# Cross-attention and a mixture-of-experts FFN: the output buffer two units deep, gathers issued between the scatter-adds, and the gate multiplication on ScalarE

**Profiler page.** One profiled execution on the slowest core, in us unless ns is written; L12 is line 12 of the kernel. 1 busy time (PEld: TensorE's weight loads), 2 busy tenths in 40 slices (PEclk: granted clock), 3 DMA queues, 4 the chain that ended last, 5 costly groups with the idle time before them and its releaser, 6 DMA issues. The chain is left out here.

```text
span 644.2 us, 10970 instructions
## 1 busy us (share of the span) xinstructions
PE 529.2 (82%) x3437; PEld 492.0 (76%) x3437; DVE 403.3 (63%) x991; ACT 202.6 (31%) x452; POOL 330.0 (51%) x365
## 2 busy tenths in 40 slices
PE   5976861749999979898899879996998699979970
PEld 3755740429999978898899779985998698979960
DVE  5688799835776575468545764567465856575410
ACT  1245461305343431244123422332332332323200
POOL 6156557025464466346735574546554656555322
PEclk9999785557999989897989898998999799999995
DMA  6245543302223332423242333233323331212221
GB/s 190 96 152 175 166 149 114 109 25 72 72 46 83 54 102 42 91 48 98 43 98 46 98 70 76 51 81 102 52 43 84 104 54 37 46 24 46 27 25 20
DMA packets 40076, 50.10 MB, mean 78 GB/s; under 512 B 4480, under 2 KB 35816, under 8 KB 40048
## 3 DMA queue, kind: packets, MB, share of 16 engines
q0 software_dynamic: 13232, 18.05, 17.2%
q1 hardware_dynamic: 22592, 27.38, 13.2%
q10 hardware_dynamic: 4224, 4.33, 2.0%
HBM read 32.14 MB, written 17.60 MB: 77 GB/s over the span
## 5 line engine op out<-in xcount | busy, mean ns | idle before, releaser
L521 POOL DMA_INDIRECT out_dram<-y_out,unit_token x72 | 116.3, 1615 | 191.6 <-DMA out_dram<-y_out,unit_token 147.4
L622 ACT ACTIVATE h_f<-bank,b1T 128x384 f32<-128x384 f32 (+1 forms) x192 | 107.4, 561 | 305.2 <-PE bank L1172 232.4
L1168 PE MATMUL bank<-in_hi,w_hi 128*128 128x384 f32 (+1 forms) x384 | 133.5, 348 | 42.0 <-ACT h_f L622 41.3
L1188 PE MATMUL bank<-w_hi,h_hi 128*128 128x256 f32 (+1 forms) x576 | 164.7, 286 | 0.5 <-DVE y_sum L976 0.5
L1189 PE MATMUL bank<-w_lo,h_hi 128*128 128x256 f32 (+1 forms) x576 | 162.2, 282 | 0.0
L1190 PE MATMUL bank<-w_hi,h_lo 128*128 128x256 f32 (+1 forms) x576 | 162.0, 281 | 0.0
L1169 PE MATMUL bank<-in_hi,w_lo 128*128 128x384 f32 (+1 forms) x384 | 131.5, 342 | 0.0
L1172 PE MATMUL bank<-in_lo,w_hi 128*128 128x384 f32 (+1 forms) x384 | 131.5, 342 | 0.0
L976 DVE TENSOR_TENSOR y_sum<-bank,b_wide 128x256 f32<-128x256 f32 (+1 forms) x72 | 30.1, 419 | 153.1 <-DMA out_dram<-y_out,unit_token 141.8
L1168 PEld LDWEIGHTS bank<-in_hi,w_hi 128*128 128x128 f32 x384 | 76.4, 199 | 46.0 <-ACT h_f L622 44.7
L1188 PEld LDWEIGHTS bank<-w_hi,h_hi 128*128 128x128 f32 (+1 forms) x576 | 105.6, 183 | 1.2 <-DVE y_sum L976 0.7
(11 more groups left out here) (168 smaller groups left out, 523.8 us busy)
## 6 DMA issues: line engine op xcount, KB each, us to landing
w_raw<-in_L_ffn_W_dram SPq DMA_DIRECT2D x16, 1024.0 KB, 5.4
rows_scratch<-rows ACTq DMA_DIRECT2D x8, 528.0 KB, 3.1
x_sb<-in_x_dram SPq DMA_DIRECT2D x16, 256.0 KB, 2.9
out_dram<-x SPq DMA_DIRECT2D x16, 256.0 KB, 3.0
gathered<-rows_scratch,unit_token POOLq DMA_INDIRECT x72, 2.8
out_dram<-y_out,unit_token POOLq DMA_INDIRECT x72, 3.9
b_wide<-in_L_ffn_b_dram SPq DMA_DIRECT2D x8, 128.0 KB, 3.1
wq_sb<-in_L_xattn_Wq_dram SPq DMA_DIRECT2D x1, 256.0 KB, 3.6
```

The source lines that it names most:

```text
L521: pool.indirect_dma_start(out[:, :], bass.IndirectOffsetOnAxis(ap=unit_token[0:n_rows, u, j:j + 1], axis=0), y_out[0:n_rows, j, :], None, ...
L622: act.activation(h_f32[:, chunk % 3, 0:N], ps_up[chunk % 3][:, 0:N], ACT.Gelu, bias=cols(b1T, HC * e + c, 1)).then_inc(gelu_made, 1)
L1168: pe.matmul(to, w1_hi[par][:, k, cut], hi, start=(k == 0), stop=False)
L1188: pe.matmul(to, hi, w2_hi[par][:, c, :], start=(c == 0), stop=False)
```

**Old kernel.**

| what | before |
|---|---|
| time, median of 3 runs | 641.57 us (639.41 to 643.0) |
| span of the profiled execution | 644.2 us |
| TensorE matmul busy | 529.2 us (82%) |
| VectorE busy | 403.3 us (63%) |
| GpSimd busy | 330.0 us (51%) |
| ScalarE busy | 202.6 us (31%) |
| scatter-add L521: busy, mean | 116.3 us in 72, 1615 ns |
| scatter-add L521: idle of GpSimd before it | 191.6 us, 147.4 of it until a scatter-add had landed |
| bias L976: idle of VectorE before it | 153.1 us, 141.8 of it until a scatter-add had landed |
| gate multiplication L978: busy, mean | 77.0 us in 72, 1069 ns |
| weights' low parts L464, L470: busy, mean | 80.5 us in 64, 1308 and 1276 ns |

**Reference program.**

```python
x = x + xattn(layernorm(x), ctx, Wq, bq, Wk, bk, Wv, bv)      # softmax attention over 64 keys
xf = layernorm(x).reshape(T, D)
gates = softmax(xf @ Wg.T)
topw, topi = top_k(gates, 2)
C = int(round(2 * T * 1.05 / 8))                  # rows of an expert beyond C are dropped
buf = the rows of xf that chose each expert       # (E, C, D)
h = gelu(einsum('ecd,edh->ech', buf, W1) + b1)    # exact gelu
y = einsum('ech,ehd->ecd', h, W2) + b2
x = x + sum over a token's experts of topw * y[its row]
```

**Patch.** The buffer `y_out` becomes two units deep. The gathers of unit u+3, which stood ahead of the low parts and the scatter-adds of unit u, are issued one behind each scatter-add of unit u; the copy of the token numbers stays ahead. The multiplication by the gate goes from VectorE to ScalarE, which waits for the scatter-adds of the unit two before. The write of zeros behind the output rows is cut into four DMAs.

```diff
-        y_out = sb("y_out", [P, UT, D])
+        y_out = sb("y_out", [P, 2, UT, D])
...
+        def landed(tiles):
+
+            return 16 * (tiles + CLEARS)
...
-            pool.dma_start(out[T:T + P, :], zeros[:, 0:D]).then_inc(y_added, 16)
+            for i in range(CLEARS):
+                part = slice(i * P // CLEARS, (i + 1) * P // CLEARS)
+                pool.dma_start(out[T + i * P // CLEARS:T + (i + 1) * P // CLEARS, :], zeros[part, 0:D]).then_inc(y_added, 16)
...
             def step3(it, u, last):
...
-                if not last or u + 3 < BODY:
-
-                    pool.wait_ge(turned, unit + 1)
-                    pool.wait_ge(gate_copied, unit + 1)
-                    gather(it, u + 3)
+                more = not last or u + 3 < BODY
+                if more:
+                    take_tokens(it, u + 3)
...
                     pool.wait_ge(y_ready, tile + 2)
 
-                    pool.wait_ge(y_added, 16 * (tile + 1))
+                    pool.wait_ge(y_added, landed(tile))
                     pool.sem_inc(pool_waits, 1)
                     pool.indirect_dma_start(
                         out[:, :], bass.IndirectOffsetOnAxis(ap=unit_token[0:n_rows, u, j:j + 1], axis=0),
-                        y_out[0:n_rows, j, :], None, compute_op=ALU.add,
+                        y_out[0:n_rows, u % 2, j, :], None, compute_op=ALU.add,
                     ).then_inc(y_added, 16)
+                    if more:
+
+                        if j == 0:
+                            pool.wait_ge(turned, unit + 1)
+                            pool.wait_ge(gate_copied, unit + 1)
+                        gather(it, u + 3, j)
...
         def _(act):
...
                 if not last or u + 2 < BODY:
                     input_high(it, u + 2)
 
+                act.wait_ge(y_added, landed(UT * (unit - 1)))
+                for j in range(UT):
+                    m, tile = tile_rows(u, j), UT * unit + j
+                    act.wait_ge(y_summed, tile + 2)
+                    act.sem_inc(act_waits, 1)
+                    act.activation(y_out[0:m, u % 2, j], y_sum[0:m, j], ACT.Copy, scale=gate_of[0:m, u % 3, j:j + 1]).then_inc(y_ready, 1)
...
         def _(dve):
...
-                dve.wait_ge(y_added, 16 * (UT * unit + 1))
+                dve.wait_ge(y_ready, UT * unit + 1)
                 for j in range(UT):
                     m, tile = tile_rows(u, j), UT * unit + j
                     dve.wait_ge(down_made, tile + 2)
                     dve.tensor_tensor(y_sum[0:m, j], ps_y[j][0:m, 0:D], b2_wide[0:m, par], ALU.add).then_inc(y_summed, 1)
-                    dve.wait_ge(y_summed, tile + 2)
-                    dve.tensor_scalar(y_out[0:m, j], y_sum[0:m, j], gate_of[0:m, u % 3, j:j + 1], None, ALU.mult).then_inc(y_ready, 1)
```

More of the change, by code:

```diff
@@ L66, in xattn_moe @@
     CHOICES = TOP_K * E
+    CLEARS = 4
     assert KD == 2 and PB == 4 and ST % UT == 0 and UE == 3 and KEYS == 64 and P < CD <= 2 * P and TILES % 2 == 0
@@ L390, in _ @@
             steps_of_part3(sp, step3)
-            sp.wait_ge(y_added, 16 * (UT * UNITS + 1))
+            sp.wait_ge(y_added, landed(UT * UNITS))
         @block.gpsimd
@@ L475, in _, with take_tokens, gather @@
             w2_low(0, 0)
-            def gather(it, u):
-                ring, index = u % 3, u % BODY
+            def take_tokens(it, u):
                 unit = BODY * it + u
[L482 to L490, removed]
+                pool.tensor_copy(unit_token[:, u % BODY], cols(slot_token, UT * unit, UT)).then_inc(unit_token_made, 1)
+            def gather(it, u, j):
+                ring, index, n_rows = u % 3, u % BODY, tile_rows(u, j)
+                if j == 0:
+                    pool.wait_ge(unit_token_made, BODY * it + u + 1)
+                    pool.sem_inc(pool_waits, 1)
+                pool.indirect_dma_start(
+                    gathered[0:n_rows, ring, j, :], None, rows_dram[:, :],
+                    bass.IndirectOffsetOnAxis(ap=unit_token[0:n_rows, index, j:j + 1], axis=0),
+                ).then_inc(rows_in[ring], 16)
             for ring in range(2):
@@ L498, in _ @@
             for u in range(3):
-                gather(0, u)
+                take_tokens(0, u)
+                for j in range(UT):
+                    gather(0, u, j)
             def step3(it, u, last):
@@ L532, in _ @@
             act.sem_inc(rows1_made, 1)
+            act.sem_inc(y_ready, 1)
             act.wait_ge(ctxT_copied, 2)
@@ L654, in _ @@
         def _(dve):
-            for begun in (y_summed, y_ready):
-                dve.sem_inc(begun, 1)
+            dve.sem_inc(y_summed, 1)
             dve.memset(zeros[:], 0.0).then_inc(zeroed, 1)
```

**Effect.** Run time went up by 5.3%.

| what | before | after |
|---|---|---|
| time, median of four runs | 641.4 us (639.41 to 643.0) | 675.82 us (673.23 to 681.56) |
| ratio to before, 95% interval | | 1.0533 (1.0465 to 1.0601) |
| span of the profiled execution | 644.2 us | 676.5 us |
| first scatter-add of unit 0 to that of unit 21 | 424.3 us | 455.7 us |
| VectorE busy, ScalarE busy | 403.3, 202.6 us | 356.9, 240.0 us |

The change made the kernel 5.3% slower. Nearly all of it lies in the 21 units that still have gathers to issue: 31.4 of the 32.3 us between the two spans. The attention part with the first unit is 2.5 us longer, and the end after unit 21 is 1.5 us shorter.

A forecast was written before the change was run, and what follows sets the result against it. The prediction took GpSimd to bound the kernel before and a new loop through the gathers after. Loop 420, weight load 12 and VectorE hold 7 gave 439 us for 21 units, 15 more: 656 us, shaded to 652, range 628 to 682.

The forecast's parts named there:

- GpSimd bound the kernel before: FFN stage before the change: GpSimd takes 20.2 us a unit, while TensorE needs 16.9 us.
- The loop's sum of 20.0 us, against 20.2 us a unit before: Scatter-adds 9.4, issue and gap 1.9, gather landing 2.8, transposes 0.9, 24 matmuls 3.2, bias to scatter-add 1.8 us.
- A weight load stretches one scatter-add, 1 us in 12 units: Weight load after a subtraction pass stretches a scatter-add by 2 us; say 1 us stays in 12 units.
- The pass over the weights holds VectorE's gate copy, 0.5 us in 14 units: The weights' subtraction pass may hold VectorE's gate copy, perhaps 0.5 us in 14 units, 7 us in the sum.
- TensorE's clock, left to the range: TensorE's short stall in each unit may lower its clock; no term in the sum, only the range stretched upward.
- 656 us shaded to 652, since part may overlap: Whole kernel: the sum gave 656 us, lowered to 652 us because part of the added terms may overlap.
- The forecast's strongest way to the other side: Gathers land before the transposes; GpSimd saves 2 to 3 us a unit, about 597 us; chance of faster 0.26.

**Why the prediction was right in its direction and too small in its size.**

The forecast was 652 us, 10 us above the kernel before; measured were 675.82 us, 34 us above it, inside the stated range of 628 to 682. The main cause is a loop that the new place of the gathers closes. Each of three gathers for the unit three ahead is issued behind one of the three scatter-adds of the current unit, and these follow each other at about 4.7 us because each must land first. TensorE transposes that gathered unit before it computes the next result, and the next scatter-adds wait for this result. One turn takes 20 us or more, so what the change saves on GpSimd and VectorE outside the turn does not come through. This is shown from three sides. With the gathers alone moved in the kernel before, it took 671.81 us, 26 us more. With the gathers alone put back in the changed kernel, it took 645.53 us, the same as the kernel before beside it (ratio 0.9993, 0.9963 to 1.0023). With the same interleaving but every gather one unit sooner, it took 590.2 us, ratio 0.9138.

- **GpSimd bound the kernel before.** Right: with the gate moved to ScalarE and the output buffer two deep but the gathers in their old place, the time did not change, though VectorE was relieved.
- **The loop's sum of 20.0 us, against 20.2 us a unit before.** Right, and in its parts too: in one undisturbed step of the changed kernel the transposes began 14.4 us after the first scatter-add (461.59 and 476.00 us), where the sum had 14.1, and the next unit's first scatter-add came 5.7 us later (481.72 us), where it had 5.9. The shortest steps are 20.1 us, and with the weight pass cut short and TensorE's wait filled with unread matmuls 19 of 21 steps have a mean of 20.1 us.
- **A weight load stretches one scatter-add, 1 us in 12 units.** Wrong, and nothing of it is there: from the first to the second scatter-add it is 4.5 to 4.8 us in all 21 units after, 6.7 us in such a unit before. The load starts when the pass ends, and in the changed kernel the first scatter-add comes over 4 us later (369.88 and 374.25 us in one unit), where before it followed at once. So 12 us of the sum fall away.
- **The pass over the weights holds VectorE's gate copy, 0.5 us in 14 units.** Too small where it acts, and the instruction was another: the pass held a subtraction of the hidden values for 5.86 us, and with it the bias behind it on VectorE. It costs about 1.8 us in a unit with the pass over W1 (21.92 us where nothing else disturbs, less 20.1), 11 us in the six such units; with the pass cut short these steps took 20.2 to 20.4 us. The Trainium skill's page SBUF — State Buffer, in "Who interferes with whom", says that a VectorE instruction with two inputs in SBUF contends with a GpSimd instruction that reads SBUF; the trace agrees with its 5.86 us, and this page of the Trainium skill would have pointed to the subtraction.
- **TensorE's clock, left to the range.** This is the step that failed: the sum priced the transposes and the next 24 matmuls at the full clock, though the stall that the same sum implied stands right ahead of them. After a wait of some 5 us they ran at 0.50, which is 1.2 GHz. It costs 1.9 us in each of the seven units with the pass over W2 (21.96 less 20.1), 1.6 us in two of the seven without a pass, and 1.2 and 1.5 us in two where the next expert begins, about 19 us in all; with the wait filled by unread matmuls the clock stayed at 1.00, and the units with the pass over W2 went to 20.23 us. The page TensorE: Matmul & The Clock Gate of the Trainium skill, in "HAM oscillation — how this bites in real kernels", tells of a kernel that falls back to the low clock at each wait for a DMA between two bursts of matmuls; the trace agrees, with 0.50 granted after such a wait.
- **656 us shaded to 652, since part may overlap.** The wrong way: the terms that were left out were larger than any overlap.

The 21 measured units split into 21 x 20.1 = 422 us, 11 for the held subtraction, 19 for the clock and 3 more in the two steps in which the program's loop jumps back, which gives 455 of the 455.7 us in the trace. The split is made from these same steps and so is no check of itself; the runs with the pass cut and the wait filled are. The prediction had 420, with 12 for the weight load, 7 for VectorE's hold and nothing for the clock. Its total for these units was 15 us above before, and the measured one is 31 us. The 12 us that the weight load was wrongly given made up for nearly half of the 26 us left out (19 for the clock, 4 for the hold, 3 at the jump back); that is luck.

The two additions do not simply subtract. With the pass cut alone, the kernel took 675.66 us (ratio 1.0463, against 1.0533 of the change): the seven steps to the next expert gave 15.5 us, and the other steps took 10.2 us back, most of it where the clock now fell in units in which it had stayed up; the first scatter-add came 4.2 us later, behind the extra instructions ahead. With the wait filled alone it took 667.71 us, and with both 658.66 us, still above the kernel before. The loop itself has to be opened.

The forecast's strongest way to the other side was that the gathers land in time for the transposes, with about 597 us. It did not happen in the change, but it is what the gathers one unit sooner do, at 590.2 us: 17.5 us a unit, with TensorE all but full.

**What to carry to other kernels.**

When a transfer is moved behind another engine's output to hide it, walk once around: from that output to the transfer, to the engine that consumes it, and back to the next output, and add up the durations; if this turn is longer than the busiest engine's work, it is the new bound. The remedy is distance, not speed: here the same instructions with the load one unit earlier turned 5% slower into 9% faster, with no buffer added. And if the turn makes TensorE wait, price what follows the wait at the clock that rows after such waits show.

**What the runs showed of the hardware that was not expected.**

A float32 subtraction on VectorE with both inputs in SBUF took 5.86 us instead of 0.55 beside four GpSimd subtractions of 4.98 us in all; in another unit it was a cast, with one input, that took 4.16 us instead of 0.36 beside three of them:

```profile
428.90 4.16 DVE L977 CAST h_hi<-h_f 128x384 fp32r<-128x384 f32 x1
```

TensorE's clock fell to 0.50 after waits of 3.6 to 6.9 us, in all seven steps with the pass over W2; of the seven shorter waits in the units without a pass it fell after two (2.39 and 2.40 us) and stayed at 1.00 after five (2.25 to 2.39 us). It also fell after two waits of 1.81 and 1.82 us, so the length of the wait alone does not tell.
